# Mamba stage: the lagged sum of the first channel set goes from VectorE to GpSimd, one pair sum the other way

## The edit

TensorE adds unit 28 after VectorE has summed units 28 and 29, where GpSimd did that sum. VectorE sums that pair and then the last one after unit 31. `finish` is split: `finish(0)` holds only the products, and GpSimd adds them to `yb` in four steps, after the pair sums of units 16 to 19 and before those of units 20 to 27. For set 1 both parts stay on VectorE, and it waits for GpSimd's four additions before it starts them.

```diff
@@ TensorE, state_space
-                pooled(28, (0, 1, 2))
                 pe.wait_ge(S["prod"], UNITS + 1)
+                add(UNITS - 4)
+                pe.wait_ge(S["prod"], UNITS + 2)
                 add(UNITS - 1)
@@ VectorE, state_space
                     for d in range(1, L):
                         tt(lag(lagged, d), lag(acc, d), of_set(du_t, p)[:, :, :, :L - d], ALU.mult)\
                             .then_inc(*did("y_lag" if d == L - 1 else None))
+
+                def lags_added(p):
+
                     dve.wait_ge(*did.latest())
                     for d in range(1, L):
                         y = of_set(yb_t, p)[:, :, :, d:]
@@
-                a, b = unit[(UNITS - 1) % NUB], unit[(UNITS - 2) % NUB]
                 dve.wait_ge(*did.latest())
-                tt(a, a, b, ALU.add).then_inc(*did("prod"))
+                for i, j in ((UNITS - 4, UNITS - 3), (UNITS - 1, UNITS - 2)):
+                    a, b = unit[i % NUB], unit[j % NUB]
+                    tt(a, a, b, ALU.add).then_inc(*did("prod"))
+                dve.wait_ge(S["du_done"], 6)
                 gate(0)
                 finish(1)
+                lags_added(1)
                 gate(1)
@@ GpSimd, state_space
-                for j in POOLED[6:]:
+                for j in POOLED[6:8]:
+                    sum_pair(j)
+                pool.wait_ge(S["y_lag"], 1)
+                for d in range(1, L):
+                    y = of_set(hm(PAT, 7 * SLOT), 0)[:, :, :, d:]
+                    pool.tensor_tensor(y, y, lag(lagged, d), ALU.add).then_inc(*did("du_done" if d == L - 1 else None))
+                    pool.wait_ge(*did.latest())
+                for j in POOLED[8:-1]:
                     sum_pair(j)
```

## The program it belongs to

```python
u = u * W_conv ...; u = silu(u)                       # u: tokens x 512
dt, Bm, Cm = split(u @ W_x)
delta = softplus(dt @ W_dt + b_dt)
A = -exp(A_log)                                       # 512 x 16
h_t = exp(delta_t * A) * h_(t-1) + (delta_t * u_t) * Bm_t
y_t = sum over the 16 states of h_t * Cm_t
y = (y + u * D_param) * silu(res)
return y @ W_out
```

## The kernel as it stood

| | |
|---|---|
| median of three runs | 552.09 us (549.87 to 553.3) |
| the profiled execution | 553.27 us, span 551.5 us |
| granted TensorE clock over the span | 0.983 |
| busy share of the span: TensorE | 92% |
| VectorE, ScalarE, GpSimd | 67%, 46%, 27% |

### Its profile

The page is one execution under the profiler, slowest core; times in us unless marked ns, Lnnn a source line. Parts: engine busy times, 40 slices in busy tenths (PEclk is TensorE's granted clock), DMA queues, the critical chain, the costliest instruction groups (busy, mean ns, idle before and its releaser), DMA issues.

```text
span 551.5 us, 7685 instructions
## 1 busy us (share of the span) xinstructions
PE 505.6 (92%) x2923; PEld 397.8 (72%) x2929; DVE 368.3 (67%) x682; ACT 256.0 (46%) x460; POOL 149.7 (27%) x112
## 2 busy tenths in 40 slices
PE   3999999999888898999998979999888999999995
PEld 2687548755445455899998858686754788999995
DVE  4575686456898975677686863968256876955563
ACT  2454221247999542446543332443354635654421
POOL 0000792001588643557660005500000050000000
PEclk9999999979999999899999999999899999999999
DMA  8940000052000019900004000000196000000000
GB/s 295 299 202 1 1 1 1 0 220 124 0 0 2 0 31 410 389 0 1 2 1 153 1 0 1 2 2 1 52 445 276 1 2 0 1 1 1 1 1 25
DMA packets 5684, 40.62 MB, mean 74 GB/s; under 512 B 596, under 2 KB 1632, under 8 KB 4368
## 3 DMA queue, kind: packets, MB, share of 16 engines
q1 hardware_dynamic: 5648, 40.13, 18.8%
HBM read 39.80 MB, written 0.33 MB: 73 GB/s over the span
## 4 chain that ended last, share of the span: by engine, by line
PE 71%; DVE 12%; ACT 7%; issue 4%; POOL 4%; DMA 1%; SPq 1%; POOLq 0%; DVEq 0%; ACTq 0%
PE bank L571 22%; PE bank L600 9%; PE bank L602 8%; PE bank L601 8%; PE bank L891 2%; POOL SCR L2866 2%; PE bank L699 2%; PE bank L695 2%; ACT SCR L2492 1%; PE bank L696 1%; PE bank L697 1%; PE bank L652 1%; DMA PAT<-in_patches 1%; PE bank L628 1%; POOL BIG L2866 1%
## 5 line engine op out<-in xcount | busy, mean ns | idle before, releaser
L2888 POOL TENSOR_TENSOR BIG_R<-BIG,WTOK_R 128x768 fp32r<-128x768 f32 x24 | 45.2, 1897 | 39.3 <-ACT WTOK_R L2440 21.0
L571 PE MATMUL bank<-H,PAT 128*128 128x160 f32 (+1 forms) x256 | 37.4, 302 | 2.6 <-issue 1.4
L600 PE MATMUL bank<-PAT_R,BIG_R 128*128 128x320 f32 x128 | 39.7, 310 | 0.0
L571 PEld LDWEIGHTS bank<-H,PAT 128*128 128x128 f32 (+1 forms) x256 | 34.7, 187 | 5.2 <-issue 3.4
L600 PE MATMUL bank<-WTOK_R,BIG_R 128*128 128x320 f32 x96 | 31.8, 331 | 0.4 <-DVE SCR L1863 0.4
L571 PE MATMUL bank<-SCR,BIG 128*128 128x512 f32 x72 | 31.8, 596 | 0.0
L602 PE MATMUL bank<-WTOK_R 128*128 128x320 f32 x96 | 31.0, 323 | 0.0
L601 PE MATMUL bank<-WTOK_R 128*128 128x320 f32 x96 | 30.9, 322 | 0.0
L2492 ACT ACTIVATE SCR<-PAT 128x640 f32<-128x640 f32 x36 | 26.6, 824 | 6.0 <-PE bank L891 6.0
L1788 DVE TENSOR_TENSOR SCR<-SCR,bank 128x1280 f32<-128x1280 f32 x18 | 26.0, 1484 | 4.8 <-PE bank L874 4.8
L891 PE MATMUL bank<-SCR,SM 128*128 128x512 f32 (+1 forms) x66 | 26.7, 528 | 2.6 <-POOL SCR L2866 2.3
(11 more groups left out here) (450 smaller groups left out, 1422.0 us busy)
## 6 DMA issues: line engine op xcount, KB each, us to landing
BIG<-in_w_exp SPq DMA_DIRECT2D x2, 4608.0 KB, 14.3
BIG<-in_w_fh SPq DMA_DIRECT2D x2, 4096.0 KB, 23.1
PAT<-in_patches SPq DMA_DIRECT2D x16, 256.0 KB
PAT<-in_w_l SPq DMA_DIRECT2D x1, 4096.0 KB, 17.6
WTOK<-in_w_tok SPq DMA_DIRECT2D x1, 2304.0 KB, 15.3
PAT<-in_w_l SPq DMA_DIRECT2D x1, 2192.0 KB, 8.2
WMAM<-in_w_mam SPq DMA_DIRECT2D x1, 2048.0 KB, 18.1
WTOK<-in_w_f SPq DMA_DIRECT2D x1, 2048.0 KB, 8.0
```

What stands on the lines that cost most here:

```text
L571: ins = pe.matmul(out, w[:, k, m0:m1], x[:, k] if xs is None else xs(k), start=(k == 0), stop=(k == tiles - 1))
L600: pe.matmul(out, wl, x, start=(first and k == 0), stop=False)
L2888: pool.tensor_tensor(BIG_R[:, c], BIG[:, c], exact(exp_hi[e % 2][:, at:at + PART]), ALU.subtract).then_inc(*did("w_lo"))
```

## Timing with the edit

New time over old: 1.0042, so close to no change.

The change makes the kernel slightly slower: the median of 22 executions is 553.95 us, that of the kernel before on the same chips 550.92 us. The ratio, which is not that of the medians, is 1.0042, with a 95% interval of 1.0023 to 1.0061, which is 2.3 us (1.3 to 3.4). Ratios and mean clocks leave out executions more than 1.5% above the fastest of the same kernel; here there are none, in the experiments they are one of ten with one filler matmul fewer and three of twelve with the idle time filled.

The account below looks back on a forecast made before the run. Near the loop's end all engines were taken to run in step, TensorE taking pairs only after GpSimd. The terms summed to 0.85 us later at the start and 0.5 to 0.8 at the end; likeliest 552.6 us, range 550.0 to 555.0.

Parts of the forecast that it names:

- GpSimd's additions fill its idle time but hold back the pair of units 20/21: Loop end, GpSimd: four additions take 3.8 to 4.0 us of 4.97 us idle; pair 20/21 can't begin earlier than before.
- VectorE loses nearly all of its gain of 2.2 us to TensorE's spreads: Loop end, VectorE: unit 21 can start 2.2 us earlier, but unit 31 ends near 198.2 instead of 198.6 us.
- The second sum on VectorE costs more than the first saves: Loop end: two VectorE sums of 1.6 us let TensorE begin unit 28 at 199.8 instead of 198.95, 0.85 us later.
- The strongest way to the other side: Loop end: VectorE keeps its 2.2 us, last units are summed at 198.0 and 199.5, banks fill 1.2 us earlier, 550.9 us.
- What follows is unchanged: Behind the loop: what comes after the closing addition fills the banks, at about 203.4 us, stays as before.
- no change that can be measured: Whole kernel: likeliest 552.6 us, with a chance of 0.93 to stay within 1%.
- The sum: Loop end: 0.85 us later at the start of TensorE's last additions, 0.5 to 0.8 us later at their end.

## Review

### Why the prediction was half right

**The main cause.** The changed kernel takes 2.3 us more (0.42%, interval 0.23 to 0.61%). Of that, 0.77 us is a longer path at the end of the Mamba loop: the first output product starts 25.65 us after the first set's lagged products instead of 24.88 us. The longer path comes from the pair sum that VectorE took over: with it alone back on GpSimd the product came after 24.55 us. The remaining 1.5 us, by the mean values, go with TensorE's clock, which falls from 2.4 to 1.2 GHz for about 3.4 us more often. Run again beside the kernel before, the changed kernel had a mean clock of 0.9834 against 0.9865, which is one such fall more per execution; over its first 22 executions it was 0.9845, which is 0.5 to 0.8 of a fall below the kernel before on the other chips (0.9862 to 0.9870). One fall cost 1.5 us (77.71 against 76.18 us for the stretch from one normalization to the next, same code). Where in the span the extra falls lie is seen only in profiled executions: nine of the eleven of this study, of all kernels, had one or two at the start of the expert layer, six had one between 300 and 400 us, and five had one at 50 to 56 us, which no change in the loop can have caused. That a shift in time behind the loop moves the clock is shown best by the changed kernel with one filler matmul (one whose result nobody reads, 0.86 us) fewer behind it, its loop as it was: it took 0.9993 of the kernel before, with a clock of 0.986 or more in 8 of 10 executions instead of 5 of 22. The kernel before with one more took 1.0045 (1.0015 to 1.0076), where the delay by itself is 1.0016, and had such a clock in 4 of 10 executions instead of 23 of 29.

**GpSimd's additions fill its idle time but hold back the pair of units 20/21: right.** They were forecast at 3.8 to 4.0 us and took 3.7; that pair started 5.65 us after the mark, the start of the first set's lagged products, against 5.63 before. With the additions put behind the last pair sum instead, the pair started 3.26 us after the mark and the first output product came 1.25 us earlier.

**VectorE loses nearly all of its gain of 2.2 us to TensorE's spreads: right.** It waited 0.75 and 1.41 us for them, where it was 0.42 us before, and ended unit 31 0.5 us earlier than before; 0.4 was forecast. Only the wait of 1.41 us is due to the late pair: with the additions last it was gone, and that of 0.75 us stayed.

**The second sum on VectorE costs more than the first saves: right.** TensorE began unit 28 0.77 us later, forecast was 0.85, and the banks filled 0.77 us later, forecast was 0.5 to 0.8. Its two sums took 1.49 us each, not 1.6. With that sum alone put back on GpSimd the product came 1.10 us earlier, 0.33 us ahead of the kernel before: the sum is the loss, the additions by themselves a small gain.

**The strongest way to the other side did not come.** It needed VectorE to keep its 2.2 us. It could not, for the spreads stand behind the pairs in TensorE's order. Its price was a little high as well: a first sum that ends at 198.0 us instead of unit 28 begun at 198.95 is 0.95 us, not 1.2. With the additions last VectorE did end unit 31 2.0 us earlier than before, and the banks filled 0.48 us earlier.

**"What follows is unchanged": wrong, and so was "no change that can be measured".** The code that follows is unchanged, its time is not. The sum stopped at the end of the loop and gave what follows a time of its own that doesn't depend on when it begins. By the mean values it was the larger part: 1.5 of 2.3 us. The profile before showed the sign of it: four falls of the clock while TensorE had work, two of them at the start of the experts, and three timed executions that spread over 3.4 us with no difference in their code. That the measured time lay within the forecast range of 550.0 to 555.0 is owed to the width of that range, not to the reason given for the centre.

The Trainium skill, page "TensorE: Matmul & The Clock Gate", section "What's actually happening", says that the gate's watching runs freely and isn't reset when a kernel starts. The traces agree in this: the same changed kernel, with the same distances from the mark on, had no fall at the experts in one execution and one in another. If that is the reason, a shift in either direction can change which idle spots bring a fall, and the counts of the kernel before with one filler more (4 of 10) and one fewer (5 of 12) fit it; that this is the mechanism is argued and not shown here.

**What stays open.** Which positions are good ones. Later by 0.86 us was worse than the kernel before (1.0045), earlier by 0.86 us probably (1.0026, 0.9996 to 1.0056), and the kernels with GpSimd's additions last were slow at both positions tried: with the output product 0.5 us earlier than before (1.0058), and with what follows it put back to its old place by a filler (1.005). The first stayed slow with TensorE's idle time ahead of unit 28 filled (1.0056). So the position doesn't explain all kernels, and what else brings their clock down is open; in one profile of theirs a fall came in the loop itself, right behind that idle time. In the changed kernel a filler in that idle time of 1.5 us gave 1.001 (0.9977 to 1.0043) without its three slowest executions, and 2.6 us more than before in the mean of all twelve, so a part of the idle time in it is neither shown nor ruled out.

### What to carry to other kernels

Work moved into the idle time of a helper engine can take away the lead that the relieved engine gained, when it stands ahead of a result that others wait for. Here VectorE kept 0.5 of its 2.4 us with GpSimd's additions ahead of the awaited pair, and 2.0 us with them behind it. At the end of a loop count who makes the last result: a sum of 1.5 us moved to the engine that finishes last cost 1.1 us, however idle the other one was on average.

In a kernel whose TensorE clock falls in some executions and not in others, a change of under a microsecond elsewhere may cost or return several times that through the clock (here 0.86 us less returned 2.7). Before such a difference is put down to the edit, delay the kernel before by the same amount with a filler and compare the mean clocks of many executions, not one profile each. A profile tells where falls lie, and falls ahead of the edit are not its doing.

### What the runs showed of the hardware

- A fall of TensorE's clock lasts about 3.4 us, in several executions twice that around 120 us, and costs 1.5 us at the start of the experts (76.2, 77.7 and 79.2 us for none, one and two, in eleven profiles) and 1.6 us between 300 and 400 us. How many an execution has varies with no change of the code: mean clocks of one kernel lay between 0.977 and 0.990, its times between 551.08 and 559.01 us.
- VectorE and GpSimd slow each other when both add two SBUF tiles: VectorE's sum of 128x1280 took 1.82 us beside GpSimd's additions and 1.49 us alone (the sum after it took 1.80 us, though only its first 0.5 us lay beside them), and the four additions 4.88 us instead of 3.71, though only their second half lay beside these sums. GpSimd's pair sums beside VectorE's products with a PSUM operand took 2.9 us as without it. The Trainium skill, page "SBUF — State Buffer", section "Who interferes with whom", says that a VectorE instruction with two SBUF inputs contends with GpSimd's reads and one with a single SBUF input does not; both rows agree. It calls the shared port pair an exclusive lock; what was seen here is a growth by a fifth to a third. What of each instruction waits for what was not looked into.
